# A mixture-of-experts layer regrouped: 39 tiles of 128 slots with stationary tokens in place of 23 blocks of 256 with stationary weights

## The edit

The slots come in tiles of 128, 39 of them, again fixed for the worst case. In the up projection the tokens are stationary and the weights move, 512 columns in one matmul, so tokens lie on partitions; four more transposes a unit turn the hidden activations for the down projection. A tile has four units of 512 hidden units. Bias rows are broadcast over the partitions and added by VectorE.

Of the weights, units 0 and 1 are fetched to staging buffers (stu, std) one tile ahead and copied in SBUF for every tile, by VectorE (up) and ScalarE (down); units 2 and 3 go straight to their place. Fetches where the expert does not change are skipped by an out-of-range index, as before; the copies are not skipped.

The normalized tokens are stored to DRAM (t2), 128 rows at a time out of two buffers, and fetched for each tile by indirect DMA. The lists of tokens, and the weight of each slot, come from 32 matmuls of one-hot matrices that VectorE builds. The table zt is started with the normalized input of each token, out of two buffers of its own; each tile's rows are weighed by ScalarE and added to zt by an indirect DMA that accumulates. The closing stage reads one row for each token from zt; ScalarE normalizes it and GpSimd adds the residual. The zero fill, the scatter and the gathers are gone.

```diff
--- before.py
+++ after.py
 KC = D // 128
 E, IH = 8, 2048
 HC = IH // 128
-NP = 8
-WR = KC * 512 + 2 * D
-B = 256
-NB = 23
+U = 4
+UW, DW = KC * 1024, 4 * D
+B = 128
+NB = 39
 assert NB == E + (2 * S - 1) // B
+NU = NB * U
+NTH = S // B
 SKIP = 1 << 20
...
+    wdn_d = nc.dram_tensor("wdn", [E * U * 128, DW], F32, kind="ExternalInput")
+    b1_d = nc.dram_tensor("b1", [E * 2, 2 * 1024], F32, kind="ExternalInput")
     b2_d = nc.dram_tensor("b2", [E, D], F32, kind="ExternalInput")
     y_d = nc.dram_tensor("y", [S, D], F32, kind="ExternalOutput")
-    wbf_d = nc.dram_tensor("wbf", [E * NP * 128, WR], BF16)
-    xs_d = nc.dram_tensor("xs", [NB * B, D], BF16)
-    ys_d = nc.dram_tensor("ys", [NB * B, D], F32)
+    wub_d = nc.dram_tensor("wub", [E * U * 128, UW], BF16)
+    wdb_d = nc.dram_tensor("wdb", [E * U * 128, DW], BF16)
+    t2_d = nc.dram_tensor("t2", [S, D], BF16)
+    zt_d = nc.dram_tensor("zt", [S + B, D], F32)
     x1_d = nc.dram_tensor("x1", [S, D], F32)
 
...
-                e.wait_ge(zeros_ok, 1)
-                e.dma_start(out=xs_d[:, :].rearrange("(n p) d -> p n d", p=128),
-                            in_=zer[:, :].unsqueeze(1).broadcast_to([128, NB * B // 128, D])).then_inc(xz_st, 16)
             elif what == "shiftcopy":
                 g = a[0]
                 e.wait_ge(hlc_ok, g + 1)
...
                             in_=wsrc[:, :, m + h * 512:m + (h + 1) * 512]).then_inc(wqk_in[h], 16)
         e.dma_start(out=woutb[:, :].rearrange("p (k m) -> p k m", k=KC),
                     in_=wout_d[:, :].rearrange("(k p) m -> p k m", p=128)).then_inc(wo_in, 16)
-        for i in range(2 * E):
-            r0 = i * NP * 64
-            e.dma_start(out=wbf_d[r0:r0 + NP * 64, :], in_=wpk_d[r0:r0 + NP * 64, :],
-                        max_dma_last_dim=8192).then_inc(wbf_st[i // 2], 16)
+        for i in range(E):
+            r0 = i * U * 128
+            e.dma_start(out=wub_d[r0:r0 + U * 128, :], in_=wup_d[r0:r0 + U * 128, :],
+                        max_dma_last_dim=8192).then_inc(wbf_st[i], 16)
+            e.dma_start(out=wdb_d[r0:r0 + U * 128, :], in_=wdn_d[r0:r0 + U * 128, :],
+                        max_dma_last_dim=8192).then_inc(wbf_st[i], 16)
...
+    o = base + U * 2 * UW
+    wdn = [at(f"wdn{u}", [128, DW], BF16, o + u * 2 * DW) for u in range(U)]
+    o += U * 2 * DW
+    stu = [at(f"stu{u}", [128, UW], BF16, o + u * 2 * UW) for u in range(2)]
+    std = [at(f"std{u}", [128, DW], BF16, o + 4 * UW + u * 2 * DW) for u in range(2)]
+    NZ = 12
+    zin = [at(f"zin{i}", [128, D], F32, o + i * 4096) for i in range(NZ)]
+    o += 4 * UW + 4 * DW
+    b1bc = at("b1bc", [128, U * 1024], F32, o)
+    xnr = [at(f"xnr{i}", [128, D], F32, o + i * 4096) for i in range(2)]
...
             e.dma_start(out=xres[:, cc * 4 * D:(cc + 1) * 4 * D].rearrange("p (t d) -> p t d", d=D),
                         in_=x1_d[cc * W:(cc + 1) * W, :].rearrange("(t p) d -> p t d", p=128)).then_inc(x1r_in[cc], 16)
         e.dma_start(out=nsb[:, :], in_=ns_d[0:1, :].broadcast_to([128, D])).then_inc(ns_in, 16)
-        e.wait_ge(xs_st, 16 * 2 * NT)
...
-
         for tt in range(NT):
-            if tt % 3 == 0:
-                e.wait_ge(y2_mm, (NB - 1) * NP + min(tt // 3, NP - 1) + 1)
+            e.wait_ge(t2_ok, tt + 1)
+            e.dma_start(out=t2_d[tt * 128:(tt + 1) * 128, :], in_=t2r[tt % 2][:, :]).then_inc(t2_st[tt % 2], 16)
+            e.wait_ge(xn_ok, tt + 1)
+            e.dma_start(out=zt_d[tt * 128:(tt + 1) * 128, :], in_=xnr[tt % 2][:, :]).then_inc(xn_st[tt % 2], 16)
+
+        for tt in range(NT):
+            if tt % 4 == 0:
+                e.wait_ge(up_mm, (NB - 1) * U + tt // 4 + 1)
             e.dma_start(out=x1b[tt][:, :], in_=x1_d[tt * 128:(tt + 1) * 128, :]).then_inc(x1_in[tt // 4], 16)
+        e.wait_ge(zt_st, 16 * NB)
+        for tt in range(NZ):
+            e.dma_start(out=zin[tt][:, :], in_=zt_d[tt * 128:(tt + 1) * 128, :]).then_inc(z_in[tt], 16)
         for tt in range(NT):
             e.wait_ge(out_ok, tt + 1)
             e.dma_start(out=y_d[tt * 128:(tt + 1) * 128, :], in_=x1b[tt][:, :]).then_inc(out_st, 16)
+            if tt + NZ < NT:
+                e.dma_start(out=zin[tt][:, :], in_=zt_d[(tt + NZ) * 128:(tt + NZ + 1) * 128, :]).then_inc(z_in[tt], 16)
         e.wait_ge(out_st, 16 * NT)
 
...
     def pool_moe(e):
-        w_last, b2_last = e.to_reg(E * NP * 128 - 1), e.to_reg(E - 1)
-        e.wait_ge(xz_st, 16)
+        w_most, b1_most, b2_most = e.to_reg(E * U * 128 - 1), e.to_reg(2 * E - 1), e.to_reg(E - 1)
...
+        def fetch(dst, table, idx, most, done):
+            e.indirect_dma_start(out=dst, out_offset=None, in_=table[:, :], in_offset=bass.IndirectOffsetOnAxis(ap=idx, axis=0),
+                                 bounds_check=most, oob_is_err=False).then_inc(done, 16)
+
+        def tokens(b):
+            e.indirect_dma_start(out=xtm[b % 3][:, :], out_offset=None, in_=t2_d[:, :],
+                                 in_offset=bass.IndirectOffsetOnAxis(ap=gidx[:, b:b + 1], axis=0)).then_inc(xtm_in[b % 3], 16)
+
+        def add_rows(b):
+            e.wait_ge(yw_ok, b + 1)
+            if b >= 1:
+                e.wait_ge(zt_st, 16 * b)
+            e.indirect_dma_start(out=zt_d[:, :], out_offset=bass.IndirectOffsetOnAxis(ap=sidx[:, b:b + 1], axis=0),
+                                 in_=ysb[b % 2][:, :], in_offset=None, compute_op=OP.add).then_inc(zt_st, 16)
+
+        e.wait_ge(wbf_st[0], 32)
+        for u in range(2):
+            e.dma_start(out=stu[u][:, :], in_=wub_d[u * 128:(u + 1) * 128, :]).then_inc(su_in[u], 16)
+            e.dma_start(out=std[u][:, :], in_=wdb_d[u * 128:(u + 1) * 128, :]).then_inc(sd_in[u], 16)
+        e.wait_ge(g_mm, NT)
+        for u in (2, 3):
+            e.dma_start(out=wdn[u][:, :], in_=wdb_d[u * 128:(u + 1) * 128, :]).then_inc(dn_in[u], 16)
+        for i in range(2):
+            e.wait_ge(t2_st[i], 8 * NT)
+            e.wait_ge(xn_st[i], 8 * NT)
+        for h in range(2):
+            e.dma_start(out=b1bc[:, h * 2048:(h + 1) * 2048],
+                        in_=b1_d[h:h + 1, :].broadcast_to([128, 2048])).then_inc(b1_in[h], 16)
+        e.dma_start(out=b2bc[:, :], in_=b2_d[0:1, :].broadcast_to([128, D])).then_inc(b2_in, 16)
+        e.wait_ge(lst_mm, 1)
+        for u in (2, 3):
+            e.dma_start(out=wup[u][:, :], in_=wub_d[u * 128:(u + 1) * 128, :]).then_inc(up_in[u], 16)
+
         e.wait_ge(idx_ok, 1)
+        tokens(0)
+        tokens(1)
+        for b in range(NB):
+            nb = b + 1
+            if nb < NB:
+                if nb < E:
+                    e.wait_ge(wbf_st[nb], 32)
+                for u in range(2):
+                    e.wait_ge(cu_ok[u], nb)
+                    fetch(stu[u][:, :], wub_d, widx[:, nb * U + u:nb * U + u + 1], w_most, su_in[u])
+            if b >= 1:
+                e.wait_ge(dn_mm, (b - 1) * U + 3)
+                fetch(wdn[2][:, :], wdb_d, widx[:, b * U + 2:b * U + 3], w_most, dn_in[2])
+            if b + 2 < NB:
+                if b >= 1:
+                    e.wait_ge(xT_mm, b)
+                tokens(b + 2)
+            if b >= 1:
+                e.wait_ge(dn_mm, (b - 1) * U + 4)
+                fetch(wdn[3][:, :], wdb_d, widx[:, b * U + 3:b * U + 4], w_most, dn_in[3])
+            if nb < NB:
+                for u in range(2):
+                    e.wait_ge(cd_ok[u], nb)
+                    fetch(std[u][:, :], wdb_d, widx[:, nb * U + u:nb * U + u + 1], w_most, sd_in[u])
+                e.wait_ge(l_ok, b * U + 2)
+                fetch(b1bc[:, 0:2048], b1_d, b1i[:, 2 * nb:2 * nb + 1], b1_most, b1_in[0])
+            if b >= 1:
+                add_rows(b - 1)
+                e.wait_ge(ye_ok, b)
+                fetch(b2bc[:, :], b2_d, b2i[:, b:b + 1], b2_most, b2_in)
+            if nb < NB:
+                for u in (2, 3):
+                    e.wait_ge(up_mm, b * U + u + 1)
+                    fetch(wup[u][:, :], wub_d, widx[:, nb * U + u:nb * U + u + 1], w_most, up_in[u])
+                e.wait_ge(l_ok, b * U + 4)
+                fetch(b1bc[:, 2048:4096], b1_d, b1i[:, 2 * nb + 1:2 * nb + 2], b1_most, b1_in[1])
+        add_rows(NB - 1)
+
         for tt in range(NT):
...
+            e.matmul(psV[1][:, s * E:NT * E], onesb[:, :], mb[:, 0:(NT - s) * E], start=False, stop=(s == NT - 1))
         for tt in range(NT):
...
+            mm = e.matmul(psY[:, 0:E], onesb[:, :], mb[:, tt * E:(tt + 1) * E], start=(tt == 0), stop=(tt == NT - 1))
         mm.then_inc(rank_mm, 1)
 
...
+        e.wait_ge(oh_ok, 1)
+        for i in range(2 * NT):
+            mm = e.matmul(psY[:, 512:512 + 6 * NB], ohr[:, i * 128:(i + 1) * 128], rhs[:, i * 6 * NB:(i + 1) * 6 * NB],
+                          start=(i == 0), stop=(i == 2 * NT - 1))
+        mm.then_inc(lst_mm, 1)
+
+        pe_xT(e, 0)
+        for n in range(NU + 2):
+            if n < NU:
+                pe_up(e, n)
+            if n >= 2:
+                pe_down(e, n - 2)
+            if 1 <= n <= NU:
```

(231 more changed lines are left out.)

373 lines of the change are left out of this document (101 added, 272 removed).

## What the kernel has to compute

```
D, S, H, HD, W = 1024, 2048, 16, 64, 512
E, K, I = 8, 2, 2048                 # experts, experts per token, hidden width
x = x + layernorm(attention(layernorm(x)))      # chunked causal attention, not touched
u = layernorm(x)
t = u * rsqrt(mean(u * u) + eps) * norm_scale
logits = t @ gate_w + gate_b
top_v, top_i = top_k(logits, 2); probs = softmax(top_v)
for e in range(E):
    h = t @ mlp1_w[e] + b1[e]                   # (S, 4096)
    glu, lin = minimum(h[..., ::2], 7), clip(h[..., 1::2], -7, 7)
    y += w[:, e] * ((glu * sigmoid(1.702 * glu) * (lin + 1)) @ mlp2_w[e] + b2[e])
x = x + layernorm(u + y)
```

## The kernel as it stood

| what | value |
|---|---|
| time, median of 3 runs | 2318.02 us |
| span of the profiled execution, slowest core | 2293.0 us |
| its own die, median span and granted clock | 2290.5 us, 0.875 |
| the other die | 2282.3 us, 0.878 |
| PE busy | 1669.9 us, 73% |
| DVE busy | 1067.2 us, 47% |
| ACT busy | 616.5 us, 27% |
| DMA traffic | 340.90 MB, mean 149 GB/s |

### Its profile

How to read it: one execution, slowest core, us unless ns; L and a number is a source line. 1 busy time by engine, 2 the same in 40 slices (tenths; PEclk the granted TensorE clock), 3 DMA queues, 4 the chain that set the end, 5 groups by cost and what they waited for, 6 DMA issues and landing times.

```text
span 2293.0 us, 32570 instructions; the slowest of 8 cores (2278.7 to 2293.0 us)
## 1 busy us (share of the span) xinstructions
PE 1669.9 (73%) x11034; PEld 1063.1 (46%) x11184; DVE 1067.2 (47%) x1818; ACT 616.5 (27%) x1280; POOL 315.2 (14%) x328
## 2 busy tenths in 40 slices
PE   0767788788788730039069999999999999999500
PEld 0223233233233210039057777777777777777300
DVE  6355566566556320133124444444444444444388
ACT  0144455555555520012011111111111111111121
POOL 2000000000000000000522222222222222222031
PEclk9899999999999775555579999999999999999855
DMA  9999999999999999999771361961816844111385
GB/s 236 189 135 111 127 146 133 116 144 141 117 123 135 130 133 150 162 136 112 187 253 29 109 206 29 314 230 37 278 29 236 307 170 138 36 29 47 128 294 182
DMA packets 103486, 340.90 MB, mean 149 GB/s; under 512 B 25776, under 2 KB 32288, under 8 KB 95136
## 3 DMA queue, kind: packets, MB, share of 16 engines
q0 software_dynamic: 69824, 239.54, 58.2%
q1 hardware_dynamic: 33504, 99.27, 14.1%
HBM read 582.90 MB, written 162.00 MB: 325 GB/s over the span
## 4 chain that ended last, share of the span: by engine, by line
PE 63%; DVE 14%; another core or an unknown queue 6%; DMA 5%; issue 5%; DVEq 4%; ACT 2%; ACTq 1%; POOL 0%; SPq 0%; POOLq 0%
PE psG L846 14%; PE psL L846 14%; PE psY L859 13%; DVE mxv L372 6%; PE psP L504 3%; PE psS L552 3%; PE psG L811 2%; DMA x<-xre 2%; PE psT L574 2%; PE psO L593 2%; PE psS L553 2%; PE psS L555 2%; DMA xres<-x 1%; PE psP L533 1%
## 5 line engine op out<-in xcount | busy, mean ns | idle before, releaser
L1064 DVE TENSOR_SCALAR tl<-psL,b1all 128x256 f32<-128x256 f32 x368 | 161.2, 479 | 506.8 <-PE psL L846 506.8
L846 PE MATMUL psG<-xfm,wsl 128*128 128x256 bf16 x2944 | 353.1, 273 | 12.4 <-ACT xfm L923 11.8
L846 PE MATMUL psL<-xfm,wsl 128*128 128x256 bf16 x2944 | 352.5, 273 | 0.0
L898 ACT ACTIVATE su<-psG,b1all 128x256 f32<-128x256 f32 x368 | 154.5, 471 | 721.7 <-PE psG L846 704.2
L859 PE MATMUL psY<-wsl,hb 128*128 128x512 bf16 x1379 | 327.8, 379 | 5.6 <-DVE hb L1070 0.7
L846 PEld LDWEIGHTS psG<-xfm,wsl 128*128 128x128 bf16 x2944 | 287.7, 98 | 80.6 <-issue 13.1
L372 DVE TENSOR_REDUCE mxv<-psS 128x1 f32<-128x768 f32 (+7 forms) x256 | 228.1, 891 | 192.7 <-PE psS L555 191.2
L846 PEld LDWEIGHTS psL<-xfm,wsl 128*128 128x128 bf16 x2944 | 288.7, 98 | 33.9
L467 ACT ACTIVATE attnT<-psT 128x512 bf16<-128x512 f32 x448 | 222.1, 507 | 299.4 <-PE psT L577 130.6
L753 POOL DMA_INDIRECT wsl<-wbf,widx x184 | 182.4, 991 | 692.9 <-PE psY L859 670.0
L859 PEld LDWEIGHTS psY<-wsl,hb 128*128 128x128 bf16 x1472 | 144.0, 98 | 135.5 <-issue 1.1
(11 more groups left out here) (173 smaller groups left out, 1596.1 us busy)
## 6 DMA issues: line engine op xcount, KB each, us to landing
wbf<-wpk POOLq DMA_DIRECT2D x16, 6144.0 KB, 555.8
ys<-ysb SPq DMA_DIRECT2D x23, 1024.0 KB
xs<-zer SPq DMA_DIRECT2D x1, 11776.0 KB, 86.5
xtm<-xs SPq DMA_DIRECT2D x23, 512.0 KB
xln<-x SPq DMA_DIRECT2D x16, 512.0 KB, 15.0
xre<-x SPq DMA_DIRECT2D x16, 512.0 KB, 14.9
x<-xre SPq DMA_DIRECT2D x16, 512.0 KB, 14.0
xres<-x SPq DMA_DIRECT2D x4, 2048.0 KB, 70.7
```

The source lines that it names most:

```text
L846: mm = e.matmul(ps[sl][:, hc * B:(hc + 1) * B], wsl[j][:, off + kc * 256 + hc * 128:off + kc * 256 + (hc + 1) * 128], xfm[b % 2][:, kc * B ...
L898: a = e.activation(su[n % 2][:, hc * B:(hc + 1) * B], psG[sl][:, hc * B:(hc + 1) * B], AF.Silu, bias=b1all[:, c:c + 1], scale=ALPHA)
L1064: e.tensor_scalar(l[:, hc * B:(hc + 1) * B], psL[sl][:, hc * B:(hc + 1) * B], b1all[:, c:c + 1], LIMIT, OP.add, OP.min)
```

## Forecast, written ahead of the run

The prediction took the expert loop as bound by TensorE, busy 978 of 984.5 us. It summed 2318 - 115 + 15 - 65 + 18 = 2171, less perhaps 10 for the fill: 2162 us, range 2100 to 2250.

## On the chip

Change in run time: +0.59%.

| | before | changed |
|---|---|---|
| time, median | 2318.68 us | 2334.22 us |
| span of the profiled execution, slowest core | 2293.0 us | 2338.8 us (core 6) |
| first up-projection matmul, core 6 | 1167.2 us | 1220.7 us |
| last TensorE work, core 6 | 2151.5 us | 2254.7 us |
| from there to the end | 141.5 us | 84.1 us |

The ratio of the times is 1.0059, with a 95% interval of 1.0033 to 1.0086: the changed kernel is slower by about 0.6%, where 2162 us had been forecast. On core 6 the start of the expert loop came 53.5 us later, the loop took 1034.0 us in place of 984.3, and the end took 57.4 us less; together 45.8 us more.

The account below looks back on a forecast made before the run.

Parts of the forecast that it names:

- TensorE streams 52,224 columns a tile: Expert loop: at 0.427 ns a column a tile takes 22.3 us; 39 tiles take 869 us, 115 less than before.
- Both copies fit beside TensorE: Expert loop: VectorE's 12 us a tile plus two copies, and ScalarE's copies, fit in TensorE's 22 us.
- all stalls together 15 us: Expert loop: allowance for fetches, accumulating stores and copies sharing one GpSimd order, with 12.6 MB an expert within about 40 us.
- 884 were forecast: Expert loop: 869 us for 39 tiles with 15 us of stalls allowed.
- The routing stage ends 18 us later: Before the expert loop: stage 35 us later, one-hot building and list matmuls 28 us, against 45 us of scatter and reload saved.
- The term of 35 us: Routing stage: delay from storing 768 KB a token tile out of two buffers while conversion fills the DMA engines.
- The fill's 10 us: Before the expert loop: removing the zero fill ends conversion earlier and gives back perhaps 10 us.
- The closing stage falls from 141.5 us to about 75: Kernel's end: gathers, weighings and one VectorE pass go; 16 MB at 245 to 300 GB/s remains, 65 us less.
- The strongest way to lose: Expert loop: each tile waits some 6 us more, 235 over 39; routing loses 60; about 2,400 us. Chance of slower 0.04.

## Review

### Why the prediction was wrong

The forecast was 2162 us, a gain of 157 us, within 2100 to 2250. It split into three: the expert loop 100 us shorter, the closing stage 65 us shorter, the start of the loop 8 us later. Measured on the slowest core of the profiled execution: the loop 49.7 us longer, the end 57.4 us shorter, the start 53.5 us later. The whole kernel went from 2318.68 to 2334.22 us, within 2% of the kernel before, an outcome that had a chance of 0.05.

**The main cause: TensorE's results were seen late on the four cores of one die, because GpSimd issued idle fetches back to back.** A fetch whose index is out of range moves no weights but still holds GpSimd about 1 us, and the changed kernel issues eleven fetches a tile, nearly all of them idle, mostly 1.3 us apart. During a train, engines that wait for TensorE start late by its record, on one die: the copy of the transposed tokens 4.5 us after the recorded end in most tiles of the slowest core, elsewhere up to 10 us. The median tile then takes 25.5 us or more where it takes 22.06 us on the other die. The loop took 1002 to 1034 us on the four disturbed cores and 921 to 939 on the others; of the slowest core's 1034 some 15 belong to one tile of 46.45 us at a change of expert, where others there took up to 31. With the idle fetches left out, and all copies, adds and matmuls kept, the time fell from 2334 us (ratio to the kernel before 1.0059) to 2218.5 us (ratio 0.9627, on a chip where the kernel before took 2307.46 us), with tiles of 22.06 us on all eight cores. Put into the kernel before, a train of eight idle fetches a block made it slower by 6.2% and produced the same late starts. In two of those executions the other die, at an undisturbed clock of 0.873 to 0.877, was no longer than without the train (2275 to 2286 us) and the time was 2433 and 2437 us, so a lower clock is not the reason.

The Trainium skill, "Perfetto Trace Analysis", section "Per-instruction lifecycle: what the profiler-reported window actually captures", says that the end shown for a TensorE instruction is an estimate from its size, and that PSUM's acknowledgement and the semaphore update come after it, outside the record. This trace agrees in that the transposes' records end at 1457.7 us and their reader, free for 4.3 us, starts at 1462.3. Whether TensorE itself ran late or only its signal did, why a train of indirect DMAs should do that, and why on one die, no run here shows.

Step by step:

- *TensorE streams 52,224 columns a tile, about 22.3 us, so 39 tiles take 869 us.* Right: 22.06 us on undisturbed cores, and on all cores once the idle fetches were gone, which is 860 us for 39.
- *Both copies fit beside TensorE, 2.5 to 4.5 us each on VectorE, 4 us on ScalarE.* Right: 2.37 us and 3.61 us, and next to nothing waited for their sources; on cores without late starts tiles kept TensorE's 22.06 us beside them.
- *Fetches, adding stores and copies share GpSimd's order; all stalls together 15 us.* This is the step that failed, by far the largest miss. The late starts are one part. The other is the change of expert: VectorE waited 95 us in 14 waits for the bias, a row broadcast over the partitions as 1 MB a half, which stands behind the next weights in the same queue. With no bias fetched, the undisturbed die's loops were about 40 us shorter. On undisturbed cores the loop took 921 to 939 us where 884 were forecast, on the slowest 1034. With the accumulating store turned into a plain one, loops were some 20 us shorter on both dies, by one run, so a part may be the sum in the store.
- *The routing stage ends 18 us later (35 for the gate stage and 28 for the lists, less 45 for the scatter and reload), less 10 for the zero fill that is gone.* Mis-sized: the loop starts 53.5 us later. The term of 35 us measured 79; what follows the gate stage got 25 us shorter, where 17 had been put. With a 256 KB and a 512 KB store for each tile of 128 tokens out of two buffers, the gate stage took 13.3 us a tile from 1036 to 1142 us, where it takes 5.0 us without them, and ended at 1170 us in place of 1091. The stores landed 19 to 20 us after their issue, where I had put 14; the DMA engines stayed full to about 1140 us, with the stores, the end of the conversion and the first loads of weights. The fill's 10 us did not come back either: the conversion's last piece landed at 1117 us before and at 1124 us after the change. The first tokens were then issued behind 4 MB of weights and landed 15 us later.
- Taking the stores away didn't give that back: with a fill during attention in their place the gate stage ended near 1130 us, but the conversion's last piece landed near 1165 us and the first up projection still stood at 1213 to 1219 us. With idle fetches, bias fetches and stores all gone, and a fill again, it stood at 1177 to 1182 us, bound by the conversion's end and the first 12.6 MB of weights. The start was 45 us later than forecast; how much of that belongs to the stores alone stays open.
- *The closing stage falls from 141.5 us to about 75.* Right within 10 us: 84 us, from the last TensorE work as before, and 76 of them from the last adding store's issue.
- *The strongest way to lose: copies, fetches and accumulating stores don't interleave, each tile waits some 6 us more.* It named the right symptom with the wrong cause, at a chance of 0.04 for a slower kernel. (Its terms add up to about 2420 us, not 2,400.) The accumulation did not make the late starts: with plain stores the disturbed tiles still took a median of 25.0 to 25.8 us. The fetches were at fault, through how many are issued in a row, not through what they moved.

With the idle fetches, the bias fetches and the stores of the gate stage all taken out, and what they do with them, the kernel took 2161 us, 0.9405 of the kernel before; the forecast of 2162 us was 0.932. That both are 2161 or 2162 us is chance, since the kernel before took 22 us less on that chip. Still the loop took 888 to 897 us there for a forecast of 884, so the sum for the compute work was sound. What was missing was a price for issuing DMAs that do nothing. The trace of the kernel before had shown one: GpSimd's issues of about 1 us each, and one late start of 11 us in its first block, beside its only long train of fetches.

### What to carry to other kernels

Count indirect DMAs by issues and by how many come in a row, not by bytes: a skipped fetch costs an issue and, in a train, other engines' time. When a loop gets finer, fetches that were one in 5 us become one in 1.3 us; fetch on a change, or join pieces, so that most tiles issue only what they need. Compare cores and dies before reading a mean, and where readers of PSUM start microseconds after the recorded end of their matmul, look at what GpSimd issues there. In the changed kernel groups of three to five issues did no harm on the disturbed die and trains of nine to 13 did; no run spaced the same number of fetches out. Small, urgent fetches such as a bias may do better ahead of large ones in a shared queue; no run here tried that.

### What the runs showed of the hardware

- Late starts behind TensorE fell on the cores of one die and nearly never on the other: cores 4 to 7 on one chip, cores 0 to 3 on another, where with two issues fewer a tile two of the four cores had few of them.
- GpSimd's issue stretches while VectorE copies bfloat16 in SBUF. On core 6:

```profile
1443.77 2.29 DVE L1226 COPY wup<-stu 128x8192 bf16<-128x8192 bf16 x1
1445.05 2.50 POOL L759 DMA_INDIRECT zt<-ysb,sidx  x1 [5.58 <-ACT ysb L998]
...
1448.50 2.48 DVE L1226 COPY wup<-stu 128x8192 bf16<-128x8192 bf16 x1
1449.20 2.65 POOL L748 DMA_INDIRECT wup<-wub,widx  x1 [0.31 <-issue]
1452.15 0.99 POOL L748 DMA_INDIRECT wup<-wub,widx  x1 [0.30 <-issue]
```

The same fetch takes 2.65 us beside a copy and 0.99 us without one. The Trainium skill, "DMA: Bandwidth & Descriptors", section "SWDGE vs HWDGE vs iDMA", says that GpSimd writes the descriptors of its DMAs into rings in SBUF and that VectorE's two-port mode locks it out of them. The trace agrees with it here, in that the long issue ends just after the copy does.
- The chip read 863.8 MB of HBM in the profiled execution where it had read 582.9 MB before, at nearly equal DMA traffic. No run explains that.
